# Transposing the attention's normalized rows by DMA in place of TensorE and ScalarE

### What is the reference?

```python
xn = layernorm(x)                                     # x: (8, 512, 256)
q, k, v = split(xn @ W_qkv.T)                         # attention, per sequence
q, k = relu(q) + 1e-6, relu(k) + 1e-6
kv = einsum('bnd,bne->bde', k, v)
z = 1 / (einsum('bnd,bd->bn', q, k.sum(1)) + 1e-6)
attn = einsum('bnd,bde,bn->bne', q, kv, z) @ W_out.T + b_out
logits = relu(xn @ Wr1 + br1) @ Wr2 + br2             # router: 2 of 8 experts for each row
ffn = shared_expert(xn) + sum(gate_e * expert_e(xn))  # each silu(x @ W1 + b1) @ W2 + b2, width 1024
out = x + attn + ffn
```

### Which lines change?

From the second batch on, SyncE issues four DMA transposes for each batch, one for each block `t` of the split rows: in 128 partitions x 512 float16, out the same as four blocks of 128x128 in `xT`. Each adds 16 to a semaphore, and 64 more stand for a batch. TensorE's 16 transposes and ScalarE's two copies stay for the first batch alone. SyncE issues the transposes ahead of the batch's other transfers; it waits for the low parts, for the last reader of the `xT` buffer (the q product), and for its store. `router_hidden` waits for the DMA instead of ScalarE.

```diff
+            def xT_rows(b, q, turn, first=False):
+                sp.wait_ge(xlo_d, b + 1)
+                if not first:
+                    sp.wait_ge(q_ps, b * 2 - 2)
+                    sp.wait_ge(xT_st[q], turn * 16 + 16)
+                sp.sem_inc(xT_turn, 1)
+                for t in range(TB):
+                    sp.dma_start_transpose(out=xT[:, q, :, :, t * P:(t + 1) * P].rearrange("p s c n -> p (s c) n"),
+                                           in_=xhl[:, q, t, :, :].rearrange("p s c -> p (s c)")).then_inc(xT_in[q], 16)
+
+            def xT_out(b, q, done, first=False):
+                if first:
+                    sp.wait_ge(xth_d, 1)
+                    sp.wait_ge(xtl_d, 1)
+                else:
+                    sp.wait_ge(xT_in[q], done * 64)
                 sp.dma_start(batch(xT_d, b), xT[:, q, :, :, :].rearrange("p s c n -> p (s c n)")).then_inc(xT_st[q], 16)
 
-            for b in range(2):
-                rows_out(b, b)
-                x_load(b + 2, b)
-            for b in range(2):
-                xT_out(b, b)
+            rows_out(0, 0)
+            x_load(2, 0)
+            xT_rows(1, 1, 0, first=True)
+            rows_out(1, 1)
+            x_load(3, 1)
+            xT_out(0, 0, 0, first=True)
+            xT_out(1, 1, 1)
             with sp.Fori(0, NB // 2 - 2) as g:
                 for q in range(2):
                     b = g * 2 + q
+                    xT_rows(b + 2, q, g + 1)
                     rows_out(b + 2, q)
                     x_load(b + 4, q)
                     base_out(b, q)
                     xo_load(b + 2, q, g)
-                    xT_out(b + 2, q)
+                    xT_out(b + 2, q, g + (1 + q))
             for b in (NB - 4, NB - 3):
+                xT_rows(b + 2, b % 2, b // 2 + 1)
                 rows_out(b + 2, b % 2)
                 base_out(b, b % 2)
                 xo_load(b + 2, b % 2, b // 2)
-                xT_out(b + 2, b % 2)
+                xT_out(b + 2, b % 2, b // 2 + 1 + b % 2)
 
             sp.wait_ge(xT_st[0], 2 * 16)
             for u in range(2):
```

On ScalarE, and on TensorE:

```diff
@@ -516,9 +534,8 @@
                     act.wait_ge(kt_ps, b - 1)
                 A(xhl[:, q, :, 0, :], xn[:, :, :], ACT.Copy).then_inc(xhi_d, 1)
 
-            def xT_hi(b, q, turn):
+            def xT_hi(b, q):
                 act.wait_ge(tr_d, b * 2 + 1)
-                act.wait_ge(xT_st[q], turn * 16 + 16)
                 A(xT[:, q, 0, :, :].rearrange("p c n -> p (c n)"), bank16(KV_B[0]), ACT.Copy).then_inc(xth_d, 1)
 
             def router(b):
@@ -575,8 +592,6 @@
                 k_part(b + 1, 1)
                 x_hi(b + 2, q, g + 1)
                 chunk(b, 0)
-                xT_hi(b + 2, q, g + 1)
-                xT_lo(b + 2, q)
                 chunk(b, 1)
                 q_part(b + 1, 0)
                 q_part(b + 1, 1)
@@ -587,7 +602,7 @@
             A(Wr[:, 0, :, :], Wrf[:, :, :], ACT.Copy, scale=S_W).then_inc(wr_hi, 1)
             x_hi(0, 0, 0, first=True)
             split_hi(0, 0, Wa[:, 0, 0, :])
-            xT_hi(0, 0, 0)
+            xT_hi(0, 0)
             xT_lo(0, 0)
             split_hi(1, 0, Wa[:, 1, 0, :])
             router(0)
@@ -597,8 +612,6 @@
             k_part(0, 1, first=True)
             v_out_hi()
             q_part(0, 0)
-            xT_hi(1, 1, 0)
-            xT_lo(1, 1)
             q_part(0, 1)
             with act.Fori(0, NB // 2 - 1) as g:
                 for q in range(2):
@@ -1129,9 +1142,12 @@
                                                       xhl[:, q, t, s, c * P:(c + 1) * P], ident[:, :])
                     ins.then_inc(tr_d, 1)
 
-            def router_hidden(b, q):
-                pe.wait_ge(xth_d, b + 1)
-                pe.wait_ge(xtl_d, b + 1)
+            def router_hidden(b, q, done):
+                if done is None:
+                    pe.wait_ge(xth_d, 1)
+                    pe.wait_ge(xtl_d, 1)
+                else:
+                    pe.wait_ge(xT_in[q], done * 64)
                 for n, (c, a, m) in enumerate(cam):
                     ins = mm(bank[N_B][0:HID, :], Wr[:, a, c, :], xT[:, q, m, c, :], start=(n == 0), stop=(n == 5))
                 ins.then_inc(hid_d, 1)
@@ -1198,17 +1214,14 @@
                                  kvo[:, m, c, 0:C + 1], start=(n == 0), stop=(n == 5))
                     ins.then_inc(n_ps, 1)
 
-            def batch(b, q, norm_ahead):
+            def batch(b, q, done):
                 kxT_product(b, q)
-                router_hidden(b + 1, 1 - q)
+                router_hidden(b + 1, 1 - q, done)
                 k_product(b + 1, 1 - q, (0,))
                 kvo_product(b)
                 k_product(b + 1, 1 - q, (1,))
                 router_logits(b + 1)
                 num_product(b, True)
-                if norm_ahead:
-                    pe.wait_ge(kv_hi, b * 2 + 4)
-                    transposes(b + 2, q)
                 q_product(b + 1, 1 - q)
 
             pe.wait_ge(consts_up, 2)
@@ -1218,21 +1231,18 @@
                 mm(bank[Q_B[0]][:, 0:P], ident[:, :], ident[:, :], start=True, stop=True)
             transposes(0, 0)
             pe.wait_ge(wr_lo, 1)
-            router_hidden(0, 0)
+            router_hidden(0, 0, None)
             pe.wait_ge(w_lo, 2)
             k_product(0, 0, (0,))
             router_logits(0)
             k_product(0, 0, (1,))
             v_out_product()
-            q_product(0, 0, (0,))
-            pe.wait_ge(kv_hi, 2)
-            transposes(1, 1)
-            q_product(0, 0, (1,))
+            q_product(0, 0)
             pe.wait_ge(vo_lo, 1)
             with pe.Fori(0, NB // 2 - 1) as g:
                 for q in range(2):
-                    batch(g * 2 + q, q, True)
-            batch(NB - 2, 0, False)
+                    batch(g * 2 + q, q, g + 1)
+            batch(NB - 2, 0, NB // 2)
 
 
             def rows_T(j, q, turn):
```

More of the change, by code:

```diff
@@ L211, in build_program @@
         tr_d, xth_d, xtl_d = sem("transposed"), sem("xT_hi_done"), sem("xT_lo_done")
+        xT_in, xT_turn = sem2("xT_transposed"), sem("xT_free")
         hid_d, r_d, lg_ps, lg_d = sem("router_hidden_done"), sem("router_relu_done"), sem("logits_product"), sem("logits_done")
@@ L267, in xo_load @@
                 sp.dma_start(xo[:, q, :], batch(x_v, b)).then_inc(xo_in[q], 16)
-            def xT_out(b, q):
-                sp.wait_ge(xth_d, b + 1)
-                sp.wait_ge(xtl_d, b + 1)
-                sp.dma_start(batch(xT_d, b), xT[:, q, :, :, :].rearrange("p s c n -> p (s c n)")).then_inc(xT_st[q], 16)
-            for b in range(2):
-                rows_out(b, b)
-                x_load(b + 2, b)
-            for b in range(2):
-                xT_out(b, b)
+            def xT_rows(b, q, turn, first=False):
[13 more added lines that the diff above has]
+                    sp.wait_ge(xT_in[q], done * 64)
+                sp.dma_start(batch(xT_d, b), xT[:, q, :, :, :].rearrange("p s c n -> p (s c n)")).then_inc(xT_st[q], 16)
+            rows_out(0, 0)
[5 more added lines that the diff above has]
+            xT_out(1, 1, 1)
             with sp.Fori(0, NB // 2 - 2) as g:
```

### Where does the old version spend its time?

The page is one execution under the profiler, slowest core; times in us unless marked ns, Lnnn a source line. Parts: engine busy times, 40 slices in busy tenths (PEclk is TensorE's granted clock), DMA queues, the critical chain, the costliest instruction groups (busy, mean ns, idle before and its releaser), DMA issues. The chain is left out here.

```text
span 772.8 us, 20976 instructions
## 1 busy us (share of the span) xinstructions
PE 740.4 (96%) x6881; PEld 645.5 (84%) x6882; DVE 391.9 (51%) x746; ACT 447.0 (58%) x875; POOL 224.1 (29%) x333
## 2 busy tenths in 40 slices
PE   5999999799888999999999999999999999998996
PEld 3877777698677999989998999899998999886885
DVE  5788885588996333223322333233323332227777
ACT  3777676478645666555655566556655565444442
POOL 3000000110004244454444444445345442231110
PEclk9999999999998999999999999999999999999999
DMA  6477765475545111111111111111111111318774
GB/s 251 136 224 251 232 217 191 138 245 151 194 139 168 61 48 48 48 48 52 43 48 54 48 41 48 54 48 47 48 48 48 48 48 35 110 52 263 233 214 157
DMA packets 37199, 88.37 MB, mean 114 GB/s; under 512 B 5520, under 2 KB 13840, under 8 KB 37040
## 3 DMA queue, kind: packets, MB, share of 16 engines
q1 hardware_dynamic: 24016, 46.25, 17.9%
q0 software_dynamic: 13152, 41.69, 17.5%
HBM read 58.83 MB, written 29.10 MB: 114 GB/s over the span
## 5 line engine op out<-in xcount | busy, mean ns | idle before, releaser
L634 ACT ACTIVATE hidden<-bank,b_columns 128x256 f32<-128x256 f32 x440 | 183.9, 471 | 229.8 <-PE bank L1254 226.4
L1254 PE MATMUL bank<-tile_rows_T,expert_weights 128*128 128x256 f16 x2640 | 303.4, 276 | 4.6 <-DMA tile_rows_T<-rows_T_scratch 3.8
L1277 PE MATMUL bank<-expert_weights,hidden_parts 128*128 (+1 forms) x2640 | 297.0, 273 | 1.2 <-DVE hidden_parts L960 1.2
L1254 PEld LDWEIGHTS bank<-tile_rows_T,expert_weights 128*128 (+1 forms) x2640 | 260.8, 99 | 37.9 <-issue 5.1
L1277 PEld LDWEIGHTS bank<-expert_weights,hidden_parts 128*128 128x128 f16 x2640 | 256.5, 98 | 30.5 <-DVE hidden_parts L960 1.5
L960 DVE SCALAR_TENSOR_TENSOR hidden_parts<-hidden,hidden_parts 128x512 f16<-128x512 f32 x220 | 145.9, 689 | 196.4 <-ACT hidden_parts L639 187.8
L639 ACT ACTIVATE hidden_parts<-hidden 128x512 f16<-128x512 f32 x220 | 132.6, 631 | 0.0
L466 POOL DMA_INDIRECT expert_out_scratch<-y_rows,scatter_rows x78 | 85.9, 1101 | 65.4 <-POOL scatter_rows L462 52.1
L450 POOL DMA_INDIRECT tile_rows<-rows_scratch,gather_rows x78 | 78.4, 1006 | 46.7 <-POOL gather_rows L445 32.9
L967 DVE SCALAR_TENSOR_TENSOR y_rows<-bank,b_rows 128x512 f32<-128x512 f32 x39 | 27.0, 691 | 119.5 <-PE bank L1277 116.9
L506 ACT ACTIVATE expert_weights<-weight_stage 128x1024 f32 (+1 forms) x38 | 39.9, 1056 | 25.9 <-DMA weight_stage<-in_wts 15.2
(11 more groups left out here) (147 smaller groups left out, 465.6 us busy)
## 6 DMA issues: line engine op xcount, KB each, us to landing
weight_stage<-in_wts POOLq DMA_DIRECT2D x20, 512.0 KB, 4.7
expert_weights<-in_x SPq DMA_DIRECT2D x16, 512.0 KB, 5.2
weight_stage<-in_wts SPq DMA_DIRECT2D x16, 512.0 KB, 4.4
rows_scratch<-normed_parts SPq DMA_DIRECT2D x8, 512.0 KB, 2.9
rows_T_scratch<-normed_T SPq DMA_DIRECT2D x8, 512.0 KB, 6.5
base_scratch<-expert_weights SPq DMA_DIRECT2D x8, 512.0 KB, 3.4
tile_rows_T<-rows_T_scratch SPq DMA_DIRECT2D x16, 256.0 KB, 4.7
weight_stage<-base_scratch SPq DMA_DIRECT2D x16, 256.0 KB, 4.9
```

The source lines that it names most:

```text
L634: ins = A(hb[:, k, i * TILE:(i + 1) * TILE], bank[UP_B[k]][:, i * TILE:(i + 1) * TILE], ACT.Silu, bias=b1s[:, ds(eb + (2 * k + i), 1)], sc ...
L1254: ins = mm(bank[UP_B[k]][:, i * TILE:(i + 1) * TILE], Wt[:, ds(e4 + c, 1), a, col:col + P].rearrange("p a n -> p (a n)"), xt[:, q, 2 * m + ...
L1277: ins = mm(bank[Y_B[q]][:, h * C:(h + 1) * C], hs[:, q, a, i, h * P:(h + 1) * P], Wt[:, ds(e4 + (2 + i // 4), 1), m, i % 4 * C:(i % 4 + 1) ...
```

### How long did it take before?

| | before |
|---|---|
| median of 3 runs | 773.42 us (773.09 to 774.53) |
| profiled execution, its time | 774.54 us |
| profiled execution, its span | 772.8 us |
| TensorE matmul busy | 740.4 us (96%) |
| VectorE busy | 391.9 us (51%) |
| ScalarE busy | 447.0 us (58%) |
| GpSimd busy | 224.1 us (29%) |
| queue of SyncE (q1) | 46.25 MB, 17.9% of 16 engines' span |
| queue of GpSimd (q0) | 41.69 MB, 17.5% |

### What did the forecast say?

TensorE was taken to bound the attention; with T of 8 us the DMA loop makes a period 17.7 us, 1.8 more, over about six periods 11 us: 784 us, 8 times in 10 between 765 and 824 us.

### Did it help?

Run time went up by 3.5%.

The changed kernel takes 800.91 us (median of 4 runs, 799.8 to 802.73) against 773.41 us (773.09 to 774.53): 27.5 us more, a ratio of 1.0348 with a 95% interval of 1.032 to 1.0376. The profiled execution has a span of 800.9 us.

What follows compares the result with a forecast made beforehand.

Steps and rivals of the forecast that it cites:

- What bounds the stage, and what is removed: Attention: TensorE sets the pace, busy 15.84 of 15.89 us; sixteen transposes of about 1.1 us go, ScalarE's copies are off the path.
- The loop through the DMA engines: Attention: a batch's complete rows pass through DMA transposes to the next router-hidden product; period the larger of 14.8 and 9.7 us + T.
- The chain from one router-hidden product to complete rows: Attention batch: router, statistics, normalization and split, following TensorE, take 9.7 us, from 60.99 to 70.69.
- T: Attention batch: time from issue to landing of the fourth DMA transpose, estimated at 7 to 9 us; break-even 6.2 us.
- the slower plain transfer and something more for reordering elements of two bytes: Basis for T of 7 to 9 us: a plain 512 KB transfer took 6.7 us, plus extra for reordering.
- The period: Attention, one router-hidden product to the next: 17.7 us with T of 8 us, 1.8 us more than now.
- the sum: Attention: 1.8 us more per period over about six periods gives 11 us, so 784 us; later stages only shift.
- The number of periods: Attention: about six periods lengthen by 1.8 us each, as the first transposed batch has more room.
- The range: Whole kernel: 8 times in 10 between 765 and 824 us; faster 0.29, same 0.04, slower 0.67.
- The way to the other side: Attention: transposes about as fast as plain transfers, T under 5 us, waits hidden, time about 766 us; faster had 0.29.

### Why was the prediction right in its direction and wrong in its size?

**Main cause.** Per batch, the four DMA transposes are complete 8.7 us after the rows are, in a loop that has room for about 5. TensorE waits for them in each of seven batches (22.4 us in all), and behind six of the seven waits its clock falls to 1.2 GHz for a time. Between 24 us and the end of the attention TensorE's idle time grew from 4.7 to 26.7 us, its products took 13.4 us longer at the lower clock, and 7 x 1.12 us of transposes went away: 22.0 + 13.4 - 7.8 = 27.5 us, before rounding. The attention's end moved by 27.5 us, and so did the median. That the idle time brings the clock down was shown by giving TensorE work that nothing reads in the waits: the granted clock of the stage rose from 0.90 to 1.00, and the kernel went from 800.91 to 791.19 us.

- **What bounds the stage, and what is removed.** Right. TensorE set the pace, its sixteen transposes were 1.1 us of a batch, and ScalarE's copies were worth nothing. With half of the DMA transposes left out, so that they kept up, a batch took 14.78 us; the forecast was 14.8.
- **The loop through the DMA engines.** Right in kind: rows, transposes, router-hidden product, and again the rows. The chain from one router-hidden product to complete rows was put at 9.7 us. It was 9.3 in the batch at whole clock (91.63 to 100.97 us), and 11.0 to 12.1 in the five others, since the chain follows TensorE and so grows with its products.
- **T, from complete rows to the last landing** (the forecast took the period as the chain's 9.7 us plus T). Put at 7 to 9 us, with 8 as the likeliest; it was 8.7. The reason given, the slower plain transfer and something more for reordering elements of two bytes, is not what the runs show, so the size owes something to luck. They show 0.3 us to the first issue, three issues of 1.27 us, one after the other, then 2.5 us to land, and 2 us more for weight loads and stores on the same engines. With the transposes cut into eight, the issue was 10.24 us and the kernel took 830.12 us; with the other transfers of SyncE and GpSimd held back, one batch had 6.7 us.
- **The period.** Forecast as 17.7 us, 1.8 more than the 15.89 of before. At whole clock it was 18.06, 2.2 more: near. The mean of the six was 19.7, 3.8 more: wrong, by the next step.
- **The step that failed: the sum had no term for TensorE's clock.** It took the period as 9.7 us + T with every product at its usual length, and gave no reason for it; the runs showed 13.4 us of lower clock in its place. The trace of before had what it takes to doubt this (timeline): in its last attention batch TensorE waits 3.81 us for VectorE, and the twelve products behind it take 2.42 us, not 1.47 as one batch earlier.

```profile
126.90 1.47 PE L1186 MATMUL bank<-v_out_weights,kx_parts 128*128 128x256 f16 x12
...
144.16 2.42 PE L1186 MATMUL bank<-v_out_weights,kx_parts 128*128 128x256 f16 x12 [3.81 <-DVE kx_parts L784]
```

  The forecast itself implied six new waits of 2.9 us each (17.7 less 14.8) and left this out. In the changed kernel the granted clock of five of six batches was 0.87 to 0.91, and of one 1.00. The Trainium skill, "TensorE: Matmul & The Clock Gate", in the section "HAM oscillation — how this bites in real kernels", tells of a kernel that falls to the lower clock at every wait for a DMA between its bursts of products; the trace agrees for six of the seven waits here, with 2.15 us for six products after one of them in place of 1.48, and not for the seventh.
- **The number of periods.** "About six" was low. The first transposed batch was said to have more room, and it waited too (2.36 us), so seven waits count. The seven waits less seven savings of 1.12 us give 773.4 + 22.4 - 7.8 = 788 us without the clock; the clock makes it 801.
- **The range** of 765 to 824 us held the time, and slower was given 0.67. The likeliest time of 784 us was 17 us too low: 13.4 us of it the clock, the rest waits. That the range still held it is partly luck, as it was argued from values of T and not from the clock.
- **The way to the other side,** transposes about as fast as plain transfers and T under 5 us, for a time near 766 us, did not come. The Trainium skill, "DMA: Bandwidth & Descriptors", section "Latency and other measured facts", gives 261 GB/s for a DMA transpose with a non-contiguous middle dimension, which makes an estimate of 2.0 us for these 512 KB. The trace does not agree for four instructions of 128 KB in a row: in the kernel that holds the other transfers back, from the first issue at 40.13 us to the product at 46.53 it was 6.4 us, or 82 GB/s. 3.8 us of it are the issues of the first three, and an issue is no shorter for half the data.

### What carries over to other kernels?

A unit of work moved from a bounding engine to DMA was a loss here, and to judge such a move ask whether the time from "data complete" to "last landing" fits into the slack of the loop that it closes. Count this time as the issues one after the other, plus one landing, plus what else is on the engines, here 0.3 + 3.8 + 2.5 + 2 us, and compare it with the slack first (5 us), the saving (1.1 us) last. When the sum says that TensorE will wait some microseconds in each turn, add a term for its clock: here it was 60% of the waits themselves, and products without use in the waits took it away. Four large transposes beat eight of half the size (800.91 against 830.12 us), because SyncE pays 1.27 us for each of either size.

### What did the runs show of the hardware that was not expected?

- A DMA transpose holds SyncE for 1.27 us, whether it is 128 x 512 or 128 x 256 elements of two bytes; a plain transfer of 512 KB took it 0.33 to 0.64 us.
- The clock fell after a wait of only 2.36 us (the product at 31.13 us then took 2.10 us in place of 1.48), and did not after one of 3.36 us (at 91.63, 1.48 us). After waits of 6.5 to 7.5 us, with eight transposes a batch, the six products took 2.77 us all seven times. So among waits of 2 to 4 us the length alone does not tell.
- Holding one queue's transfers back (SyncE's) changed nothing, 802.33 against 800.91 us, while GpSimd's loads, on another queue, still came in the middle of the transposes; holding both back gave 790.15 us.
